# Last attention projection: buffers in pairs, unrolled turns, and denominators inverted on chip

**Trace summary.** One profiled execution on the slowest core, in us unless ns is written; L12 is line 12 of the kernel. 1 busy time (PEld: TensorE's weight loads), 2 busy tenths in 40 slices (PEclk: granted clock), 3 DMA queues, 4 the chain that ended last, 5 costly groups with the idle time before them and its releaser, 6 DMA issues. The chain is left out here.

```text
span 3054.3 us, 58451 instructions
## 1 busy us (share of the span) xinstructions
PE 2689.5 (88%) x14782; PEld 1372.2 (45%) x14783; DVE 1808.9 (59%) x3881; ACT 1442.7 (47%) x2927; POOL 588.5 (19%) x815
## 2 busy tenths in 40 slices
PE   7996999999999999999968968888845399999996
PEld 4664233333333333333315534444434377777775
DVE  4664988787878787878815746555523522222221
ACT  2332377676767676767762325555611022222221
POOL 2444100000000000000003541111113433333332
PEclk9998799999999999999988988999966799999998
DMA  6776655555545454545315646766655211211223
GB/s 203 228 216 168 74 62 62 62 62 62 62 60 65 51 66 52 66 51 66 41 33 171 191 132 124 132 128 126 119 155 182 87 31 31 34 31 31 33 33 74
DMA packets 496920, 279.26 MB, mean 91 GB/s; under 512 B 309520, under 2 KB 463008, under 8 KB 496512
## 3 DMA queue, kind: packets, MB, share of 16 engines
q1 hardware_dynamic: 466176, 235.90, 40.5%
q0 software_dynamic: 16192, 30.16, 5.1%
q10 hardware_dynamic: 14336, 10.63, 1.1%
HBM read 176.41 MB, written 103.57 MB: 92 GB/s over the span
## 5 line engine op out<-in xcount | busy, mean ns | idle before, releaser
L731 DVE TENSOR_REDUCE att_cross_neg_max<-att_cross_ps_s 128x1 f32<-128x401 f32 x2048 | 1031.0, 567 | 222.3 <-PE att_cross_ps_s L650 219.9
L806 ACT ACTIVATE att_cross_probs<-att_cross_ps_st 128x512 f32<-128x512 f32 (+1 forms) x1664 | 882.9, 601 | 342.7 <-PE att_cross_ps_st L669 324.7
L650 PE MATMUL att_cross_ps_s<-att_cross_k_pack,att_cross_q_pack 96*128 96x401 bf16 x2048 | 665.9, 348 | 29.1 <-DMA att_cross_q_pack<-q_parts 28.6
L669 PE MATMUL att_cross_ps_st<-att_cross_q_pack,att_cross_k_pack 99*128 99x512 bf16 (+1 forms) x1664 | 641.9, 389 | 34.9 <-issue 28.8
L684 PE MATMUL att_cross_ps_o<-att_cross_probs,att_cross_v_tiles 128*32 128x512 f32 (+1 forms) x3328 | 451.7, 615 | 0.1
L650 PEld LDWEIGHTS att_cross_ps_s<-att_cross_k_pack,att_cross_q_pack 96*128 96x128 bf16 x2048 | 203.3, 99 | 402.0 <-DVE att_cross_neg_max L731 236.2
L731 DVE TENSOR_REDUCE att_self_neg_max<-att_self_ps_s 128x1 f32<-128x128 f32 (+3 forms) x512 | 225.1, 486 | 170.6 <-PE att_self_ps_s L653 167.2
L669 PEld LDWEIGHTS att_cross_ps_st<-att_cross_q_pack,att_cross_k_pack 99*128 99x128 bf16 (+1 forms) x1664 | 165.6, 100 | 339.1 <-ACT att_cross_probs L806 192.4
L806 ACT ACTIVATE att_self_probs<-att_self_ps_st 128x256 f32<-128x256 f32 (+3 forms) x512 | 207.1, 441 | 156.9 <-PE att_self_ps_st L672 146.6
L1803 DVE COPY moe_hiddenT<-moe_ps_h 128x256 f32<-128x256 f32 x142 | 60.3, 425 | 296.7 <-PE moe_ps_h L1706 296.7
L777 POOL CAST att_cross_neg_max_parts<-att_cross_neg_max_merged 128x16 bf16<-128x16 f32 x32 | 6.3, 196 | 1190.5 <-DVE att_cross_neg_max_merged L724 1190.5
(11 more groups left out here) (222 smaller groups left out, 3059.0 us busy)
## 6 DMA issues: line engine op xcount, KB each, us to landing
att_cross_k_pack<-k_parts SPq DMA_DIRECT2D x192, 200.1 KB, 6.6
k_parts<-in_part SPq DMA_DIRECT2D x72, 256.0 KB, 3.1
in_rows<-in_ctx_dram SPq DMA_DIRECT2D x24, 512.0 KB, 4.3
v_rows<-in_v_biased SPq DMA_DIRECT2D x24, 512.0 KB, 2.9
att_cross_q_pack<-q_parts SPq DMA_DIRECT2D x192, 64.0 KB, 7.6
att_cross_v_tiles<-v_rows SPq DMA_DIRECT2D x128, 96.0 KB
att_self_k_pack<-k_parts SPq DMA_DIRECT2D x192, 64.0 KB, 3.5
att_self_q_pack<-q_parts SPq DMA_DIRECT2D x192, 64.0 KB, 3.6
```

The source lines that it names most:

```text
L650: mm = nc.tensor.matmul(ps_s[bank][:, 0:w], qp[v.buf][0:SROWS, j, q * P:(q + 1) * P], kp[v.buf][0:SROWS, j, s:s + w], start=True, stop=not ...
L669: mm = nc.tensor.matmul(ps_st[bank_of_step[s]][0:rows, q0:SEQ], kp[u.buf][0:MROWS, j, t * P:t * P + rows], qp[u.buf][0:MROWS, j, q0:SEQ], ...
L731: nc.vector.tensor_reduce(nmax[v.odd][:, j * QT + q, i:i + 1], ps_s[bank][:, 0:w], AX.X, ALU.max, negate=True).then_inc(s_read, 1)
L806: nc.scalar.activation(pr[0:rows, (u.odd * STEPS + s) % RING, q0:SEQ], ps_st[bank_of_step[s]][0:rows, q0:SEQ], ACT.Exp).then_inc(exp_done, 1)
```

**Timings so far.**

- time, median of 3 runs: 3050.87 us (3049.5 to 3056.14)
- time of the profiled execution: 3056.09 us
- its span: 3054.3 us
- TensorE busy: 2689.5 us (88%)
- VectorE busy: 1808.9 us (59%)
- ScalarE busy: 1442.7 us (47%)
- GpSimd busy: 588.5 us (19%)
- reads and writes of memory: 92 GB/s over the span

**Reference program.**

```python
out = jnp.einsum('bhqk,bhkd->bhqd', attn, v)          # attn = softmax: divided by its row sums
out = out.transpose(0, 2, 1, 3).reshape(B, S, EMBED)
h = x + out @ wo                                      # residual
xf = rmsnorm(h, g2)                                   # hn_rows in the kernel
logits = xf @ w_router                                # then top 2 of 8 experts
y = h + moe(xf)                                       # the layer's input is added at the end as well
```

**Change tried.** The separate inversion behind the self attention goes. The last projection loads the 128 rows of denominators itself, inverts all of them once and keeps them on chip. For each batch two products of TensorE with a 0/1 matrix (`pick`, copied from the identity) bring the inverses of the batch's heads to the 128 rows of the attention output, in PSUM, where the multiplication reads them. The attention output, both residual inputs, y and the normed rows have two buffers each. The parts of a batch are issued by unrolled turns in place of a loop, with other lags, and SyncE issues the stores as well as the loads. The sum of the residual is written over its input.

```diff
-def finish_self(nc, out_rows, inverse, x1_rows, h0_rows, y_rows, hn_rows, keep, batches):
+def unrolled(steps, parts):
+    deep = max(lag for lag, _ in parts)
+    for t in range(steps + deep):
+        for lag, part in parts:
+            if 0 <= t - lag < steps:
+                part(t - lag)
+
+def finish_self(nc, out_rows, x1_rows, h0_rows, y_rows, hn_rows, keep, batches):
     logits = keep["logits"]
+    heads = HEADS // KC
+    groups = GROUPS // KC
...
-        oT = p.sb("oT", [P, KC, SEQ])
-        inv = p.sb("inv_rows", [P, KC, SEQ])
+        pair = lambda name, shape: [p.sb(f"{name}{i}", shape) for i in range(2)]
+        den = p.sb("den", [P, SEQ])
+        pick = p.sb("pick_heads", [P, batches * KC, HD, heads])
+        inv = p.sb("inv", [P, SEQ])
+        oT = pair("oT", [P, KC, SEQ])
         on = p.sb("o_normed", [P, KC, SEQ])
-        x1 = p.sb("x1", [P, QT, DIM])
-        h0 = p.sb("h0", [P, QT, DIM])
-        h = p.sb("h", [P, QT, DIM])
-        y = p.sb("y", [P, QT, DIM])
+        x1 = pair("x1", [P, QT, DIM])
+        h0 = pair("h0", [P, QT, DIM])
+        y = pair("y", [P, QT, DIM])
         hr = p.sb("h_rms", [P, QT, DIM])
-        hn = p.sb("h_normed", [P, QT, DIM])
+        hn = pair("h_normed", [P, QT, DIM])
...
+        ps_i = p.ps("ps_i", [P, KC, SEQ])
...
             @block.sync
             def _(sp):
                 def load_attention(b):
-                    sp.wait_ge(on_ready, b + 1)
-                    load_attention_out(sp, out_rows, inverse, oT, inv, b, att_in)
+                    if b >= 2:
+                        sp.wait_ge(on_ready, b - 1)
+                    for c in range(KC):
+                        at = b * GROUPS + c * groups
+                        src = out_rows[at:at + groups, :, :].rearrange("u (j w) n -> w u j n", w=VW)[0:HD]
+                        sp.dma_start(oT[b % 2][:, c, :], src).then_inc(oT_in[b % 2], 16)
 
                 def load_rows(b):
+                    if b >= 2:
+                        sp.wait_ge(y_ready, b - 1)
+                        sp.wait_ge(hr_ready, b - 1)
+                    for src, dst in ((x1_rows, x1), (h0_rows, h0)):
+                        sp.dma_start(dst[b % 2][:, :, :], batch_rows(src, b)).then_inc(rows_in[b % 2], 16)
+
+                def store_y(b):
                     sp.wait_ge(y_ready, b + 1)
...
-                turns(sp, batches, ((1, load_rows), (0, load_attention)))
+                    sp.dma_start(batch_rows(y_rows, b), y[b % 2][:, :, :]).then_inc(y_sent[b % 2], 16)
+
+                def store_normed(b):
+                    sp.wait_ge(hn_ready, b + 1)
+                    sp.dma_start(batch_rows(hn_rows, b), hn[b % 2][:, :, :]).then_inc(hn_sent[b % 2], 16)
+
+                src = out_rows.rearrange("u (j w) n -> u j w n", w=VW)[:, :, HD, :].rearrange("u j n -> (u j) n")
+                sp.dma_start(den[:, :], src).then_inc(den_in, 16)
+                unrolled(batches, ((0, load_attention), (3, store_normed), (1, load_rows), (3, store_y)))
...
             @block.tensor
             def _(pe):
-                pe.sem_inc(turned, 1)
+                def spread(b):
+                    if b == 0:
+                        pe.wait_ge(pick_ready, 1)
+                        pe.wait_ge(inv_ready, 1)
+                    else:
+                        pe.wait_ge(on_ready, b)
+                    for c in range(KC):
+                        rows = pick[:, b * KC + c, :, :].rearrange("p d h -> p (d h)")
+                        last = nc.tensor.matmul(ps_i[:, c, :], rows, inv[:, :], start=True, stop=True)
+                    last.then_inc(spread_done, 1)
...
-                turns(pe, batches, ((2, turn_rows), (0, out_product), (2, router)))
+                unrolled(batches, ((0, spread), (3, turn_rows), (1, out_product), (3, router)))
...
             @block.vector
             def _(dve):
+                nc.vector.tensor_copy(pick[:, :, :, :], keep["ident"].rearrange("p (s h) -> p s h", h=heads)
+                                      .unsqueeze(2).broadcast_to([P, batches * KC, HD, heads])).then_inc(pick_ready, 1)
+                dve.wait_ge(den_in, 16)
+                nc.vector.reciprocal(inv[:, :], den[:, :]).then_inc(inv_ready, 1)
 
                 def divide(b):
-                    dve.wait_ge(att_in, (b + 1) * ATT_LOADS)
-                    nc.vector.tensor_tensor(on[:, :, :], oT[:, :, :], inv[:, :, :], ALU.mult).then_inc(on_ready, 1)
+                    dve.wait_ge(oT_in[b % 2], (b // 2 + 1) * 16 * KC)
+                    dve.wait_ge(spread_done, b + 1)
+                    if b >= 1:
+                        dve.wait_ge(o_done, b)
+                    nc.vector.tensor_tensor(on[:, :, :], oT[b % 2][:, :, :], ps_i[:, :, :], ALU.mult)\
+                      .then_inc(on_ready, 1)
 
                 def residual(b):
                     dve.wait_ge(o_done, b + 1)
-                    dve.wait_ge(rows_in, (b + 1) * 32)
-                    dve.wait_ge(y_ready, b + 1)
-                    dve.wait_ge(hr_ready, b + 1)
-                    nc.vector.tensor_tensor(h[:, :, :], ps_o[:, :, :], h0[:, :, :], ALU.add).then_inc(h_ready, 1)
+                    dve.wait_ge(rows_in[b % 2], (b // 2 + 1) * 32)
+                    nc.vector.tensor_tensor(h0[b % 2][:, :, :], ps_o[:, :, :], h0[b % 2][:, :, :], ALU.add)\
+                      .then_inc(h_ready, 1)
...
-                turns(dve, batches, ((1, residual), (0, divide), (1, mean_square), (1, rms_inverse),
-                                     (3, take_logits)))
+                unrolled(batches, ((1, residual), (0, divide), (1, mean_square), (1, rms_inverse),
+                                   (3, take_logits)))
...
             @block.scalar
             def _(act):
...
-                turns(act, batches, ((2, take_turned), (0, root_mean_square), (0, scale_rows), (0, store_y),
-                                     (1, store_normed)))
+                unrolled(batches, ((3, take_turned), (1, root_mean_square), (1, scale_rows)))
...
             @block.gpsimd
             def _(pool):
                 def add(b):
                     pool.wait_ge(h_ready, b + 1)
-                    pool.wait_ge(y_sent, (b + 1) * 16)
-                    nc.gpsimd.tensor_tensor(y[:, :, :], x1[:, :, :], h[:, :, :], ALU.add).then_inc(y_ready, 1)
+                    if b >= 2:
+                        pool.wait_ge(y_sent[b % 2], b // 2 * 16)
+                    nc.gpsimd.tensor_tensor(y[b % 2][:, :, :], x1[b % 2][:, :, :], h0[b % 2][:, :, :], ALU.add)\
+                      .then_inc(y_ready, 1)
 
                 def weigh(b):
-                    pool.wait_ge(hr_ready, b + 2)
-                    pool.wait_ge(turned, b + 1)
-                    pool.wait_ge(hn_sent, (b + 1) * 16)
+                    pool.wait_ge(hr_ready, b + 1)
+                    if b >= 2:
+                        pool.wait_ge(turned, b - 1)
+                        pool.wait_ge(hn_sent[b % 2], b // 2 * 16)
...
-                turns(pool, batches, ((0, add), (0, weigh)))
+                unrolled(batches, ((0, add), (0, weigh)))
...
         attention(nc, q2_parts, k2_parts, v2_rows, out2_rows, SEQ, True, keep, units, beside)
-        invert_denominators(nc, out2_rows, inverse2, True, units)
...
-        finish_self(nc, out2_rows, inverse2, x1_rows, h0_rows, sums, hn_rows, keep, batches)
+        finish_self(nc, out2_rows, x1_rows, h0_rows, sums, hn_rows, keep, batches)
```

More of the change, by code:

```diff
@@ L846, in attention, with invert_denominators @@
         p.clear()
-def invert_denominators(nc, out_rows, inverse, own, units):
+def invert_denominators(nc, out_rows, inverse, units):
     n = units * GH
     with ExitStack() as stack:
-        p = Prog(nc, stack, "inv_self_" if own else "inv_cross_")
+        p = Prog(nc, stack, "inv_cross_")
         den = p.sb("den", [n, SEQ])
@@ L1180, in finish_self @@
         ps_l = p.ps("ps_l", [P, QT, EXPERTS])
-        att_in = p.sem("att_in")
-        rows_in = p.sem("rows_in")
+        sem_pair = lambda name: [p.sem(f"{name}{i}") for i in range(2)]
+        den_in = p.sem("den_in")
+        pick_ready = p.sem("pick_ready")
+        inv_ready = p.sem("inv_ready")
+        oT_in = sem_pair("oT_in")
+        rows_in = sem_pair("rows_in")
+        spread_done = p.sem("spread_done")
         on_ready = p.sem("on_ready")
@@ L1195, in finish_self, with batch_rows @@
         l_ready = p.sem("l_ready")
-        y_sent = p.sem("y_sent")
-        hn_sent = p.sem("hn_sent")
+        y_sent = sem_pair("y_sent")
+        hn_sent = sem_pair("hn_sent")
+        def batch_rows(rows, b):
+            return rows[b * SEQ:(b + 1) * SEQ, :].rearrange("(t p) d -> p t d", p=P)
         with nc.Block() as block:
@@ L1202, in load_attention @@
                 def load_attention(b):
-                    sp.wait_ge(on_ready, b + 1)
-                    load_attention_out(sp, out_rows, inverse, oT, inv, b, att_in)
-                def load_rows(b):
-                    sp.wait_ge(y_ready, b + 1)
```

(97 more changed lines are left out.)

**Effect.** Change in run time: -1.7%.

The changed kernel takes 2998.7 us (median of 4 runs, 2996.98 to 3004.72) against 3050.84 us before: ratio 0.9829, 95% interval 0.9811 to 0.9848. That is 52.1 us less, at the lower edge of the forecast range.

What follows compares the result with a forecast made beforehand. The prediction took the last projection to be bound by waits on single buffers, with no engine full. 7 us at the head plus 34 in the batches minus 3 given back made 38 us, so 3013 us; range 2998 to 3030 us.

Steps and rivals of the forecast that it cites:

- bound by waits: Last projection: no engine is full; each buffer exists once, so loads start only after their readers; 15.2 us a batch.
- 7 us at the head: Start of the last projection: two 0/1 products replace storing and reloading the inverses, a 10.06 us idle; saves about 7 us.
- 34 us in the batches: Steady part of the last projection: seven batches fall from 15.2 to 10.3 us each, saving 34 us.
- 3 us given back: Cost of the change: 0/1 columns, more semaphores to clear and unrolled code lose 3 us.
- shortest batch of 8.5 us: Last projection, fast end of the range: DMA-bound batches near 8.5 us, kernel at 2998 us.
- 10.3 us a batch: Last projection, steady part: expected time from residual to residual after the change, against 15.2 us before.
- 8.3 us of TensorE: TensorE's work per batch in the last projection, spread included: 11.0 us at clock 0.68, 8.3 near 0.9.
- The idle term: Between two output products: one residual and one division, 2.8 us on VectorE, mostly beside the router product.
- The spread's price: TensorE's two 0/1 products of 512 columns per batch: 1.4 us, perhaps 2 at the low clock.
- The way to slower: Shared load/store queue: rows behind stores double the 5 us wait before each residual; about 3079 us; chance of slower 0.02.
- DMA at 8.4 us a batch as the floor: Last projection's transfers: five equal streams in place of six need 67 us instead of 80, 8.4 a batch.

**Why the gain was larger than forecast, and where the forecast's steps stood.**

Here "the stage" is the last projection from the self attention's last copy to the start of routing; its head ends with the first residual sum, a batch lasts from one residual sum to the next, and the tail follows the last. "The spread" is the pair of 0/1 products of one batch.

**The main cause.** The forecast was that the stage is bound by waits, since each buffer exists once. That is shown: most of the gain comes from waits that the second buffers, the new lags and the single issuing queue remove together. With the pairs of buffers, the new lags and the single issuing queue alone, the separate inversion and all its bytes kept, the kernel went from 3052.48 to 3011.4 us, and the stage from 157.4 to 111.1 us; the whole change brought it to 110.4 (107.8 in a second trace). In the trace GpSimd had waited 71.4 us for the store of the normed rows to leave their only buffer, and VectorE 40.3 us for the residual's rows; after the change these are 0 and 6.0 us. How much of it is the buffers themselves stays open: the pairs, the lags and the move of the stores to SyncE were not taken apart from one another. In the kernel before, ScalarE issued the store of the normed rows 3.1 to 10.1 us after they were complete, behind its work for the next batch, and the store landed about 8 us after that in most passes. By this reading an earlier issue would shorten GpSimd's wait with one buffer too; no run tried it. Unrolling without anything else gave a ratio of 1.0008 (0.9996 to 1.0021), so by itself it is not a cause.

**The sum.** It was 7 us at the head, 34 us in the batches, 3 us given back: 38 us, so 3013 us. Measured from trace to trace it is 4.9 us at the head, 40.3 us in the batches, and 1.8 us gained at the tail: 47.0 us. A second trace of the changed kernel gives 6.5, 41.0 and 2.2: 49.7 us. The direction was right, and the time, 2998.7 us, is only just inside the range of 2998 to 3030. The forecast's own terms with its shortest batch of 8.5 us give 7 + 46.9 - 3 = 51 us, or 3000 us, above the measured 2998.7. That the range holds the result is luck in part: its lower end was set 2 us below what its terms give.

**The batch.** 10.3 us a batch was forecast from 8.3 us of TensorE at a clock near 0.9 plus about 2 us of idle time. The figure of the first part held: from 2252 to 2300 us TensorE is busy for 43.73 of 48 us at a mean clock of 0.89, which is 8.6 us in a batch of 9.44. Its parts did not, and that they add up is luck: the spreads took 12.8 of the 43.73 us and all else 30.9, or 2.5 and 6.1 us in a batch, where the forecast at clock 0.9 had 1.1 and 7.3. The spread was counted too low, and the rest took less than forecast, as it ran nearer to full clock (the output product from 2279.4 us at 1.00). The idle term was mis-sized: 4.3 us in 48, or 0.8 us a batch, since the router's product covers the residual and the division, in most of these batches all but for a gap of 0.76 us.

**The spread's price.** Two products of 512 columns were forecast at 1.4 to 2 us, from 0.35 us for one of 256 columns. That figure divides the 45.1 us of the output product before by its 128 instructions; a float32 product is two instructions in this trace, so the 45.1 us stood for 64 products of 0.70 us. The spread takes 1.98 us at full clock and 3.5 to 3.8 us where the clock was near half. It lies in TensorE's cycle: within one run, batches with a spread of 1.98 us took 8.76 us and those with 3.51 and 3.55 took 10.28 and 10.32.

**The head.** The forecast of 7 us, for the inverses that no longer go through memory, left out that the spread of batch 1 stands ahead of the first output product in TensorE's program. That spread takes 3.78 us in the first trace, near half clock, and 1.98 us in the second; the head gained 4.9 and 6.5 us. With the inversion and the 0/1 product put in alone, in an order that has no second spread there, it gained 8.5 us.

**The 3 us given back.** They were for the copy of the 0/1 columns, more semaphores and unrolled code. No such cost shows. The copy of the 0/1 columns takes 1.23 us and runs while the denominators are loading, and the part from the last residual to routing is 1.8 us shorter.

**The way to slower.** It was that loads and stores on one queue, issued in program order, would double the wait before each residual, to about 3079 us. The wait fell from 40.3 us to 6.0 us in all. Yet the mechanism exists and is part of the next limit. With the 0/1 products of batches 1 to 7 left out, those batches being divided by batch 0's denominators, a batch still took 8.82 us, with 3.2 to 4.4 us of waiting for rows before six of the eight residuals. The rows of the batch two ahead are issued behind the store of the normed rows, 3.3 us after their buffers were free and 0.99 us after GpSimd is done, and land 7 us later. How much of those 7 us is traffic stays open, as the DMA engines are 92% busy there. The Trainium skill, "DMA: Bandwidth & Descriptors", section "Issuing engines are not separate DMA queues", says that DMAs started by SyncE and ScalarE end on the same 16 engines and interleave. By that rule merging the two queues should cost no bandwidth in itself; no run here isolates it, and what the traces show is only that one queue with six streams kept the DMA engines busy for all of a 44.9 us stretch (1.01 by the profile's count), at 327 GB/s.

**What the saved bytes were worth.** The forecast had DMA at 8.4 us a batch as the floor and took the drop from six streams to five for a gain. With six streams and no spread a batch took 8.97 us; with five and no spread 8.82; with five and the spread 9.44 and 9.33. Dropping the stream gained 0.15 us a batch, and the spread that replaces it costs 0.5 to 0.6. In the traces of the changed kernel the 0/1 product gains at the head (5.0 and 6.6 us) and loses in the batches (3.3 and 2.5) and at the tail (1.1 and 0.8). With single buffers it was worth 18.0 us of stage, on top of pairs 0.7 to 3.3. The medians put it higher on top of pairs, at 11.0 and 7.1 us (52.1 and 48.2 against 41.1); in the traces what goes beyond the stage lies in stretches whose code both kernels share, and whether it is chance is not shown.

**Outside the stage.** 52.1 us between the medians against 47.0 us of stage between the traces leaves about 5 us. No part of the change accounts for them: the self attention, the same code in all kernels, took 367.7 to 381.4 us, at a granted clock of 0.96 to 0.97 where it took 370.1 or less and 0.94 to 0.95 where it took 376.6 or more. The changed kernel itself took 368.0 us there in its first trace and 376.6 us in a second, whose set of runs was 48.2 us faster than before. Of the first result, then, an estimated 47 to 50 us are the change, by the two traces of its stage.

**What to carry to other kernels.**

When a stage is bound by waits, ask of each saving whether it removes the same wait as another: here pairs of buffers with the new lags and one queue gave 46.3 us of the stage, the dropped transfers and the inversion on chip alone 18.0, both together 47.0 to 49.7. Where an engine waits for a store to leave its buffer, look first at when the store was issued. Size the stage after the change from the cycles that remain (TensorE's work per batch plus its one uncovered gap, and the store-then-load order of the issuing engine over two batches), and count float32 products, not instructions. A product added to fill in for a transfer is not free once TensorE's work is the longest cycle: there 1.5 us more on TensorE made the batch 1.5 us longer.

**What the runs showed of the hardware.**

TensorE's granted clock moved within a single batch. In the changed kernel a spread right after an idle gap of 0.76 us ran at 0.53, about 1.2 GHz, and the output product behind it at 1.00, 2.4 GHz, in two batches in a row (3.68 and 3.60 us in place of 1.98). The gap alone does not decide it: after the same 0.76 us other spreads of this kernel took 1.98 and 1.99 us. With the products doubled, the last four spreads had the same gap of 0.76 us, and the clock was 1.00 from 2226 to 2303 us. The Trainium skill, "TensorE: Matmul & The Clock Gate", section "Part 1: The HAM clock gate (the "warmup" mystery)", states that the clock is either half or full and nothing between. The traces fit that: the same four instructions take 1.98 us or up to 3.78, and where they took 2.80 and 2.70 in the second trace, the mean granted clock was 0.69 (2242.4 to 2245.1 us) and 0.71 (2290.1 to 2292.7 us), as it would be if it changed on the way.

In one execution, more TensorE work cost little and the clock stayed up: 3.0 us over seven batches for seven more spreads of 3.70 - 1.98 = 1.7 us each at full clock. That the added work kept the clock up is not shown. The other three executions of that kernel took 11 to 16 us longer, at a lower mean clock, and none of them has a trace.

A sixth fewer bytes, at 92 to 101% busy DMA engines, changed the batch by 0.15 us: with five streams, a busy share of 92% did not mean that bytes alone were the limit. Whether they were with six, at 101% and 327 GB/s, is not shown.
